# A CIN recommendation kernel: seven fields of both tiles by TensorE look-up, shorter VectorE instructions, gathers issued in twos

## The chip, the cores and the metric

The kernel runs on the 8 cores of one Trainium2 chip. The batch of 2048 rows is split evenly, 256 rows a core, and the cores don't talk to each other. The metric is the device time of the slowest core in microseconds (us). Each core has TensorE (PE), VectorE (DVE), ScalarE (ACT), GpSimd (POOL) and a queue that issues DMAs (SP).

## What is computed

Each of 26 integer ids of a row picks a 32-wide row of its own table. The 26 rows make `e`; two layers of products over field pairs (CIN) are summed over the 32 columns, and a three-layer network ends in one number a row.

```python
e  = stack([tbl_f[ids[:, f]] for f in range(26)], axis=1)     # 2048 x 26 x 32
x1 = einsum('bik,bjk,hij->bhk', e, e, W1) + b1                # 128 channels
x2 = einsum('bik,bjk,hij->bhk', x1, e, W2) + b2
z  = concatenate([x1, x2], axis=1).sum(-1)                    # 2048 x 256
h  = relu(concatenate([z, dense_ctx], 1) @ W_top1 + b_top1)   # 512
y  = relu(h @ W_top2 + b_top2) @ W_top3
```

The tables have 1000, 1250, 12500 or 125000 rows. All is float32.

## The kernel before

A core handles its 256 batch rows as two tiles (`NTILE`) of 128. The fields are sorted by table size and cut into groups A (8 fields), B (8) and C (10).

**Fetching the rows.** Most fields of a tile are fetched by GpSimd: one indirect DMA (a *gather*) for each field and tile, line 384, which reads 128 table rows of 128 bytes to `rows[n]`. They stand in GpSimd's queue one after the other, with no wait among them: tile 0 in the order B, A, C, then tile 1 in the order A, B, C (`XREADY`, line 255). The 1000-row tables of the first fields are not gathered: their rows are looked up by TensorE as products of a one-hot matrix (`onehot`, line 488, built by VectorE from ids that TensorE spreads, line 833) with the table, split in three bf16 parts (lines 499 and 501). `HOT = (7, 4)` says how many fields of each tile go that way: 7 of tile 0 and 4 of tile 1. So there are 52 - 11 = 41 gathers, 19 for tile 0 (8 of B, 1 of A, 10 of C) and 22 for tile 1 (4 of A, 8 of B, 10 of C).

**What a tile does.** For each group VectorE waits for the group's gathers, transposes `rows` to `x` (lines 431 and 432), and multiplies pairs of fields to `prod` (`within`, line 442, and `across`, line 453). ScalarE copies `x` to a block diagonal matrix `diag` (`spread`, line 579). Both write with a step of a whole 128-column block between neighbouring elements (256 words in `prod`, 108 in `diag`). TensorE then multiplies `prod` by `diag` in four `quarter`s (lines 752 and 757), and ScalarE saves the sums. `z` (line 768) multiplies them by `weights`, and `h1`, `h2` and `y` are the network on top.

**The weights.** `weights` depends on no ids. TensorE multiplies W2 with the symmetric part of W1 (`v_sum`, line 700, 26 results `V`, saved by ScalarE at line 637), VectorE adds the symmetric halves of `V` (lines 412, 420, 522 and 526: trains of short additions of 8 to 160 elements and two of 640), and TensorE transposes the result (`turn`, line 727). The weights of the network (`wt1`, `wt1d`, `wt2`, over 1 MB) overwrite `w2`, and so the SP queue loads them when the last `v_sum` is done (lines 348 to 351).

**Order.** Every engine's order is written out by hand in its block; semaphores link them. C of tile 1 is the last group to be gathered. After it come the last transposes, the first piece of `spread(1, 2)`, the four quarters of tile 1 with the network of tile 0 between them, and `z(1)` to `y(1)`.

Of the kernel before, what the change touches and what calls it, by code (L numbers as in the profile page):

```python
# [35 lines left out]
P = 128  # L36
# [22 lines left out]
HOT = (7, 4)  # L59
# [8 lines left out]
assert NHOT <= NA and NHOT <= 2 * HOT_BANK and NU <= 3 * BANK and all(ROWS_OF[f] == HP * HCH for f in FIELDS[:NHOT])  # L68
# [57 lines left out]
XA = 0  # L126
# [6 lines left out]
V_FIRST, V_SECOND = 13, 14  # L133
# [35 lines left out]
def build(nc, t):  # L169
    with ExitStack() as ctx:  # L170
# [96 lines left out]

        def sums_ps(n, q):

            return sum_ps[(n + q) % 2]  # L270
# [37 lines left out]
        def part(i):  # L308

            return table[0:HP, i * NCH * K:(i + 1) * NCH * K]  # L310

        def upper(i):
            return view(table16, 0, HP, i * NCH * K * 2 + 1, [[2, NCH * K]])
# [12 lines left out]
        def ids_ps(bank):  # L326

            return (gen[1][:, :], sum_ps[0][:, 2 * BANK:], sum_ps[1][:, 2 * BANK:])[bank]
# [34 lines left out]
        def _(pool):  # L363
# [15 lines left out]
            pool.wait_ge(index_in, 16)  # L379
            for n in range(NTILE):  # L380
                for g in XREADY[n]:
                    f0, m = GROUPS[g]
                    for f in range(max(f0, HOT[n]), f0 + m):
# [3 lines left out]
                        ).then_inc(gathered[n][g], 16)  # L387

        @block.vector
        def _(dve):  # L390
# [45 lines left out]
            def p(first, count, row, dims):  # L436
                return view(prod, 0, P, first * 2 * P + row, dims + [[2 * P, count]])

            def xs(n, first, count, slot, dims):
                return view(x[n], 0, P, slot * G + first, dims + [[1, count]])  # L440
# [11 lines left out]

            def across(n):

                mul(p(0, G, P, [[NB, NA], [1, NB]]), xs(n, 0, G, XA, [[G, NA], [0, NB]]), xs(n, 0, G, XB, [[0, NA], [G, NB]]), ALU.mult)  # L455
# [36 lines left out]
            for u in range(U):  # L492
                last = nc.vector.memset(view(diag, u * K, (u + 1) * K, u * COL0 + NF, [[U * COL0, G]]), 1.0)
            last.then_inc(diag_set, 1)

            nc.vector.memset(view(prod, 0, P, ONE0, [[2 * P, G]]), 1.0)
# [4 lines left out]
            add(part(2), part(1), upper(1), ALU.subtract).then_inc(part_ready, 1)  # L501
# [3 lines left out]
            within(0, 1)  # L505
            add_hot(0)
            transposes(0, 0)
            within(0, 0)
# [3 lines left out]
            add_hot(1)  # L512

            dve.wait_ge(v_saved, C0)
            done = symmetric(A0, NA, B0, NB) + symmetric(B0, NB, A0, NA)
            transposes(0, 2)
            for piece in range(PIECES):
                within(0, 2, *last_groups(piece)).then_inc(prod_ready, 1)
            dve.wait_ge(v_saved, NF)
            done += symmetric(A0, NA, C0, NC) + symmetric(B0, NB, C0, NC)  # L520
            ab_c = v(C0, VAB, [(1, 0, NC), (0, NB, NA), (0, 1, NB)])
            add(ab_c, ab_c, v(B0, VC, [(0, 1, NC), (0, NC, NA), (1, 0, NB)]), ALU.add).then_inc(v_added, 1)
            dve.wait_ge(v_added, done + 1)
            symmetric_rest(A0, NA, C0, NC)
            symmetric_rest(B0, NB, C0, NC)
            add(view(v_abc, 0, P, 0, [[NABP, NC], [NB, NA], [1, NB]]), ab_c,
                v(A0, VC + NA * NC, [(0, 1, NC), (1, 0, NA), (0, NC, NB)]), ALU.add).then_inc(v_ready, 1)
            done += 1 + symmetric(C0, NC, A0, NAB)
# [13 lines left out]
            within(1, 0)  # L542
            within(1, 1)
# [25 lines left out]
        def _(act):  # L569
# [9 lines left out]
            def spread(n, g, first=0, count=G):  # L579
# [3 lines left out]
                for u in range(U):  # L583
                    last = nc.scalar.copy(view(diag, u * K, (u + 1) * K, (first * U + u) * COL0 + f0, [[1, m], [U * COL0, count]]),  # L584
                                          view(x[n], u * K, (u + 1) * K, SLOT_OF[f0] * G + first, [[G, m], [1, count]]))
# [69 lines left out]
            for piece in range(1, PIECES):  # L655
                spread_last(0, piece)
            for turn in range(TURNS_W1):
                save_weights(act, nc.scalar.copy, turn)
            for q in range(2):
                save_block0(0, q)  # L660
# [275 lines left out]
```

## Time and profile before

| | |
|---|---|
| time, median of 3 runs | 116.57 us (114.18 to 138.13) |
| time of the profiled execution | 114.05 us |
| its slowest core (4), first to last instruction | 112.0 us |
| busy there: PE, DVE, ACT, POOL | 84.9, 60.2, 54.3, 59.9 us |
| gathers | 41, one at a time on GpSimd |
| last gather starts | 73.65 us |
| TensorE idle while the last gathers run | 68.3 to 78.2 us |

All figures are of core 4 of the profiled execution where no other core is named. 2.05 us of the time (114.05 - 112.0) lie outside the span. An instruction of GpSimd that issues a gather is busy while it writes the descriptors; the data land later.

### The profile page before, as it was taken

How to read it: one execution, taken by the hardware profiler on the slowest of the kernel's cores; microseconds unless marked ns; L12 is line 12 of the kernel's file. 1: busy time of each engine (PE TensorE's matmuls, PEld its weight loads, DVE VectorE, ACT ScalarE, POOL GpSimd, SP SyncE). 2: the span in 40 equal slices, each digit the busy share in tenths (PEclk: the TensorE clock that was granted, in tenths of full speed). 3: DMA queues.
4: the chain of work that ended last, by engine and by line, in shares of the span. 5: the costliest groups of instructions: out<-in, count | busy, mean ns of one | idle time of the engine just before them, and what ended most of it. 6: DMA issues, size and time to landing. Idle time of an engine off the chain costs nothing.

```text
span 111.9 us, 1752 instructions; the slowest of 8 cores (106.6 to 112.0 us)
## 1 busy us (share of the span) xinstructions
PE 85.6 (77%) x677; PEld 74.8 (67%) x677; DVE 59.9 (54%) x151; ACT 54.4 (49%) x114; POOL 60.6 (54%) x51
## 2 busy tenths in 40 slices
PE   6729999995900079999899992002999999999993
PEld 4525568862600079999899991002999998999990
DVE  5497938999800599999879991009402012200021
ACT  5703678579700299368559930007844635300231
POOL 5788787789877787788878797730000000000000
PEclk9995999999998555899999999955569999999999
DMA  1899920000058200000010200000000000020000
GB/s 19 198 271 241 326 70 17 6 15 0 9 126 278 18 12 9 15 6 12 6 17 13 34 6 10 14 12 0 0 0 6 0 0 0 6 29 0 0 0 0
DMA packets 3345, 5.04 MB, mean 45 GB/s; under 512 B 1173, under 2 KB 2173, under 8 KB 3338
## 3 DMA queue, kind: packets, MB, share of 16 engines
q1 hardware_dynamic: 2026, 4.26, 13.7%
q0 software_dynamic: 1312, 0.67, 4.6%
q8 instruction: 5, 0.08, 0.3%
q14 instruction: 2, 0.02, 0.1%
HBM read 4.77 MB, written 0.00 MB: 43 GB/s over the span
## 4 chain that ended last, share of the span: by engine, by line
POOL 50%; PE 29%; issue 11%; DMA 4%; POOLq 2%; ACT 1%; DVE 1%
POOL rows L384 50%; PE sum_ps L752 8%; PE gen L768 7%; PE sum_ps L757 5%; POOLq L170 2%; DMA rows<-tbl,index 2%; PE sum_ps L802 2%; PE sum_ps L790 2%; PE gen L802 2%; PE gen L790 2%; DMA index<-ids 2%; ACT diag L584 1%; PE sum_ps L786 1%; PE gen L821 1%; DVE x L431 0%
## 5 line engine op out<-in xcount | busy, mean ns | idle before, releaser
L384 POOL DMA_INDIRECT rows<-tbl,index x41 | 59.1, 1441 | 12.6 <-issue 12.2
L752 PE MATMUL sum_ps<-diag,prod 128*128 128x108 f32 x128 | 19.9, 314 | 18.9 <-ACT diag L584 18.9
L752 PEld LDWEIGHTS sum_ps<-diag,prod 128*128 128x128 f32 x128 | 18.5, 227 | 19.5 <-ACT diag L584 10.2
L584 ACT COPY diag<-x 32x256 f32<-32x256 f32 (+2 forms) x32 | 18.5, 578 | 19.6 <-DVE x L432 19.2
L700 PE MATMUL sum_ps<-V,w_sb 128*128 128x352 f32 x52 | 18.3, 505 | 4.1 <-DMA w_sb<-w 2.7
L700 PEld LDWEIGHTS sum_ps<-V,w_sb 128*128 128x128 f32 x52 | 10.4, 207 | 10.8 <-issue 4.3
L637 ACT COPY V<-sum_ps 128x352 f32<-128x352 f32 x26 | 11.3, 456 | 8.6 <-PE sum_ps L700 6.9
L446 DVE TENSOR_TENSOR prod<-x 128x1024 f32<-128x1024 f32 (+2 forms) x8 | 13.9, 1751 | 0.2
L757 PE MATMUL sum_ps<-diag,prod 128*80 128x64 f32 x128 | 12.7, 256 | 0.0
L757 PEld LDWEIGHTS sum_ps<-diag,prod 128*80 128x80 f32 x128 | 12.4, 175 | 0.0
L431 DVE STREAM_TRANSPOSE x<-rows 128x256 f32<-128x256 f32 (+1 forms) x6 | 2.8, 463 | 17.7 <-DMA rows<-tbl,index 17.7
L594 ACT COPY sums_all<-sum_ps 128x864 f32<-128x864 f32 x6 | 5.3, 879 | 5.7 <-PE sum_ps L752 5.7
L768 PE MATMUL sum_ps<-sums_all,weights 128*128 128x128 f32 (+1 forms) x66 | 7.6, 277 | 0.0
L768 PE MATMUL gen<-sums_all,weights 128*128 128x128 f32 (+1 forms) x66 | 7.6, 277 | 0.0
L455 DVE TENSOR_TENSOR prod<-x 128x2048 f32<-128x2048 f32 x2 | 7.5, 3766 | 0.0
L768 PEld LDWEIGHTS sum_ps<-sums_all,weights 128*128 128x128 f32 (+1 forms) x66 | 7.4, 192 | 0.1
L768 PEld LDWEIGHTS gen<-sums_all,weights 128*128 128x128 f32 (+1 forms) x66 | 7.4, 192 | 0.1
L412 DVE TENSOR_TENSOR V<-V 128x40 f32<-128x40 f32 (+19 forms) x42 | 7.0, 251 | 0.0
L554 DVE TENSOR_SCALAR h_sb<-sum_ps,small_sb 128x128 f32<-128x128 f32 x2 | 0.7, 350 | 10.9 <-PE sum_ps L790 10.8
L420 DVE TENSOR_TENSOR V<-V 128x40 f32<-128x40 f32 (+18 forms) x37 | 5.8, 237 | 0.1
L605 ACT COPY sums_all<-sum_ps 64x192 f32<-64x192 f32 x8 | 2.5, 312 | 6.7 <-PE sum_ps L757 6.7
L474 DVE COPY sums_all<-sum_ps 128x432 f32<-128x432 f32 x4 | 2.4, 605 | 4.9 <-PE sum_ps L752 4.9
(84 smaller groups left out, 91.0 us busy)
## 6 DMA issues: line engine op xcount, KB each, us to landing
w_sb<-wt SPq DMA_DIRECT2D x2, 512.0 KB, 4.5
weights<-table SPq DMA_DIRECT2D x1, 784.0 KB
rows<-tbl,index POOLq DMA_INDIRECT x41, 3.2
w_sb<-w SPq DMA_DIRECT2D x2, 256.0 KB, 7.0
w_sb<-w SPq DMA_DIRECT2D x1, 448.0 KB, 10.2
w_sb<-w SPq DMA_DIRECT2D x1, 384.0 KB, 9.7
w_raw<-w SPq DMA_DIRECT2D x1, 352.0 KB, 4.2
w_sb<-w SPq DMA_DIRECT2D x1, 320.0 KB, 9.2
```

The lines of the kernel that those rows point to most:

```text
L384: pool.indirect_dma_start(out=rows[n][:, f * K:(f + 1) * K], out_offset=None, in_=t[f"tbl_{FIELDS[f]}"], in_offset=bass.IndirectOffsetOnAx ...
L412: add(out, out, v(f0 + j, at + i * step_f, [(0, step_m, m), (1, step_f, count)]), ALU.add).then_inc(v_added, 1)
L420: last = add(out, out, v(f0 + i, at + j * step_f, [(0, step_m, m), (1, step_f, count)]), ALU.add)
L446: last = mul(p(first, count, row, [[m, shifts], [1, m]]), xs(n, first, count, slot, [[0, shifts], [G, m]]), xs(n, first, count, slot, [[G, ...
L455: mul(p(0, G, P, [[NB, NA], [1, NB]]), xs(n, 0, G, XA, [[G, NA], [0, NB]]), xs(n, 0, G, XB, [[0, NA], [G, NB]]), ALU.mult)
L584: last = nc.scalar.copy(view(diag, u * K, (u + 1) * K, (first * U + u) * COL0 + f0, [[1, m], [U * COL0, count]]), view(x[n], u * K, (u + 1 ...
L594: nc.scalar.copy(view(sums[n], 0, R0, at, [[TILE, COL0], [BANKG * U, 2], [1, BANKG * U]]), view(sums_ps(n, q), 0, R0, 0, [[1, COL0], [BANK ...
L637: nc.scalar.copy(V[:, m * VL:(m + 1) * VL], v_ps(m)).then_inc(v_saved, 1)
L700: nc.tensor.matmul(v_ps(m), w2[:, m * H:(m + 1) * H], V[:, W1S:W1S + VL], start=True, stop=True).then_inc(v_summed, 1)
L752: last = nc.tensor.matmul(ps[0:R0, o:o + U * COL0], prod[:, lhs:lhs + R0], diag[:, rhs:rhs + U * COL0], start=True, stop=True)
L757: last = nc.tensor.matmul(ps[0:R1, o:o + U * COL1_READ], prod[:, lhs + P:lhs + P + R1], view(diag, 0, P, rhs + C0 - COL1_PAD, [[COL0, U], ...
L768: return nc.tensor.matmul(out, weights[0:r, c * H:(c + 1) * H], values, start=start, stop=stop)
```

## The change

- `HOT = (7, 7)`: three more fields of tile 1 are looked up. 14 look-ups of 128 ids, 38 gathers (19 for each tile).
- From the tenth gather on, GpSimd waits ahead of every second gather until the gather just issued has landed (`FREE, BUNCH = 9, 2`): 15 waits.
- `prod` and `diag` are laid out so that two neighbouring groups of rows alternate word by word. VectorE and ScalarE write two neighbouring words at a time, and TensorE reads every second word.
- `within` of groups A and B runs in two halves, `across` in four quarters, the table's parts and the sums of 640 in 7 and 2 pieces.
- TensorE's look-ups alternate with `v_sum`, unit by unit; VectorE's additions to `V` that need 18 results move ahead of `add_hot(0)`, and `add_hot(1)` behind group C of tile 0; `quarter(0, 0)` moves ahead of the first two `turn`s.

```diff
-HOT = (7, 4)
+HOT = (7, 7)
-V_FIRST, V_SECOND = 13, 14
+V_FIRST = 13
+FREE, BUNCH = 9, 2
+        def prod_columns(g, first, count):
+            pair, odd = pairs(g)
+            return view(prod, 0, P, (pair * 2 * P + first) * 2 + odd, [[2, count]])
...
+            issued, landing = 0, None
             for n in range(NTILE):
                 for g in XREADY[n]:
                     f0, m = GROUPS[g]
-                    for f in range(max(f0, HOT[n]), f0 + m):
+                    first = max(f0, HOT[n])
+                    for f in range(first, f0 + m):
+                        if issued >= FREE and (issued - FREE) % BUNCH == 0:
+                            pool.wait_ge(*landing)
                         pool.indirect_dma_start(
...
+                        issued, landing = issued + 1, (gathered[n][g], 16 * (f - first + 1))
...
             def p(first, count, row, dims):
-                return view(prod, 0, P, first * 2 * P + row, dims + [[2 * P, count]])
+                return view(prod, 0, P, first * 2 * P + 2 * row, [[2 * step, n] for step, n in dims] + [[4 * P, count // 2], [1, 2]])
...
+            def within_halves(n, g):
+                within(n, g, 0, G // 2)
+                return within(n, g, G // 2, G // 2)
             def across(n):
-                mul(p(0, G, P, ...), xs(n, 0, G, XA, ...), xs(n, 0, G, XB, ...), ALU.mult)
+                for first in range(0, G, QG):
+                    mul(p(first, QG, P, ...), xs(n, first, QG, XA, ...), xs(n, first, QG, XB, ...), ALU.mult)
...
-            add(part(1), part(0), upper(0), ALU.subtract).then_inc(part_ready, 1)
+            for f in range(NHOT):
+                last = add(field_part(1, f), field_part(0, f), upper(0, f), ALU.subtract)
...
             transposes(0, 1)
-            within(0, 1)
+            within_halves(0, 1)
+            dve.wait_ge(v_saved, C0)
+            done = symmetric(A0, NA, B0, NB) + symmetric(B0, NB, A0, NA)
             add_hot(0)
```

GpSimd's queue from the constants on, before: all gathers follow each other (`rows<-tbl,index` is a gather).

```order
L374 IOTA first_row 128x1
L377 MEMSET diag 128x540
L384 DMA rows<-tbl,index 128x32 [waits index_in]
L384 DMA rows<-tbl,index 128x32 x40
L170 UNCONDITIONAL_BRANCH
```

And now, down to the second gather of tile 1's group B (`gathered0a` counts the landings of tile 0's group A, and so on):

```order
L405 DMA rows<-tbl,index 128x32 [waits index_in]
L405 DMA rows<-tbl,index 128x32 x8
L405 DMA rows<-tbl,index 128x32 [waits gathered0a]
L405 DMA rows<-tbl,index 128x32
L405 DMA rows<-tbl,index 128x32 [waits gathered0c]
L405 DMA rows<-tbl,index 128x32
```

The pair with one wait ahead of it goes on to the end, 15 waits in all; the last wait has one gather behind it.

VectorE's queue from the table's parts to the first sums of look-ups, before:

```order
L499 TENSOR_TENSOR weights<-weights 125x1792 [waits table_in]
L501 TENSOR_TENSOR weights<-weights 125x1792 [waits part_ready]
L431 STREAM_TRANSPOSE x<-rows 128x256 [waits gathered0b]
L432 STREAM_TRANSPOSE x<-rows 128x96
L446 TENSOR_TENSOR prod<-x 128x32x32 [waits x_ready0]
L449 TENSOR_TENSOR prod<-x 128x4x32
L462 TENSOR_REDUCE rows<-gen 128x160 [waits looked_up]
```

And now at the same place:

```order
L527 TENSOR_TENSOR weights<-weights 125x256 [waits table_in]
L527 TENSOR_TENSOR weights<-weights 125x256 x6
L531 TENSOR_TENSOR weights<-weights 125x256 [waits part_ready]
L531 TENSOR_TENSOR weights<-weights 125x256 x6
L453 STREAM_TRANSPOSE x<-rows 128x256 [waits gathered0b]
L454 STREAM_TRANSPOSE x<-rows 128x96
L468 TENSOR_TENSOR prod<-x 128x32x8x2 [waits x_ready0]
L471 TENSOR_TENSOR prod<-x 128x4x8x2
L468 TENSOR_TENSOR prod<-x 128x32x8x2
L471 TENSOR_TENSOR prod<-x 128x4x8x2
L434 TENSOR_TENSOR V<-V 128x8x8 [waits v_saved]
```

The long instructions came apart into pieces of 256 and 512 elements, and 16 additions to `V` took the place behind them.

## Rows read from the trace of the kernel before

**Rows 1.** Core 4's chain that ended last, in time order: start us, us, what.

```profile
0.75 2.95 DMA index<-ids
3.70 0.28 issue
3.98 1.10 POOL rows L384
...
72.40 0.94 POOL rows L384
73.34 0.30 issue
73.65 2.35 DMA rows<-tbl,index
...
77.80 0.34 ACT diag L584
...
78.19 3.75 PE sum_ps L752 x16
```

**Rows 2.** Windows, gathers alone: stretch, length, GpSimd busy (count), clock, DMA share, GB/s.

```profile
3.90:17.70 13.80, 11.19 (x9) 1.00 0.79 215
17.70:74.70 57.00, 47.23 (x32) 0.89 0.15 31
```

**Rows 3.** The same for the stretch of VectorE's additions to V.

```profile
42.70:56.00 13.30, 11.03 (x7) 0.91 0.07 10
```

**Rows 4.** GpSimd's timeline: start us, us, what, count, idle before.

```profile
16.66 0.94 POOL L384 DMA_INDIRECT rows<-tbl,index  x1 [0.30 <-issue]
17.91 0.94 POOL L384 DMA_INDIRECT rows<-tbl,index  x1 [0.30 <-issue]
...
25.23 3.51 POOL L384 DMA_INDIRECT rows<-tbl,index  x1 [0.30 <-issue]
```

**Rows 5.** VectorE's timeline, same columns.

```profile
24.29 3.73 DVE L455 TENSOR_TENSOR prod<-x 128x2048 f32<-128x2048 f32 x1
...
38.24 0.51 DVE L431 STREAM_TRANSPOSE x<-rows 128x320 f32<-128x320 f32 x1 [7.21 <-DMA rows<-tbl,index]
...
42.05 2.38 DVE L412 TENSOR_TENSOR V<-V 128x80 f32<-128x80 f32 x16
...
51.25 3.78 DVE L420 TENSOR_TENSOR V<-V 128x56 f32<-128x56 f32 x23
```

**Rows 6.** Groups by shape, VectorE: busy us, mean ns | idle before.

```profile
L446 DVE TENSOR_TENSOR prod<-x 128x1024 f32<-128x1024 f32 x4 | 7.9, 1970 | 0.1
L455 DVE TENSOR_TENSOR prod<-x 128x2048 f32<-128x2048 f32 x2 | 7.5, 3758 | 0.0
L499 DVE TENSOR_TENSOR weights<-weights 125x1792 f32<-125x1792 f32 x1 | 2.0, 2026 | 0.2 <-issue 0.2
```

**Rows 7.** Core 2, line 384 from 68.2 us, then from 31.3 to 36 us: landings.

```profile
DMA to landing us min/median/max: 2.3/2.3/2.4
DMA to landing us min/median/max: 2.5/3.9/4.9
```

**Rows 8.** SP's timeline: the first load of the network's weights.

```profile
31.53 0.33 SPq L349 DMA_DIRECT2D w_sb<-wt  x1
```

**Rows 9.** Windows, all engines: PE, PEld, DVE, ACT, POOL busy (count), TensorE's clock.

```profile
68.30:75.90 7.60, 0.00 (x0) 0.00 (x0) 0.00 (x0) 0.00 (x0) 4.77 (x6) 0.77 0.09 13
78.20:81.90 3.70, 3.70 (x18) 3.70 (x19) 1.78 (x2) 3.02 (x6) 0.00 (x0) 0.50 0.00 0
```

**Rows 10.** TensorE's timeline: five look-ups of tile 0, then tile 1's second quarter.

```profile
18.04 1.91 PE L708 MATMUL gen<-weights,sums_all 125*128 125x96 bf16 x40
...
85.11 1.93 PE L752 MATMUL sum_ps<-diag,prod 128*128 128x108 f32 x16
86.88 1.29 PE L757 MATMUL sum_ps<-diag,prod 128*80 128x64 f32 x16
88.01 2.00 PE L802 MATMUL gen<-h_sb,w_sb 128*128 128x128 f32 x16
```

More of the change, by code:

```diff
@@ L67 @@
 HOT_BANK = BANK // (PARTS * K)
-assert NHOT <= NA and NHOT <= 2 * HOT_BANK and NU <= 3 * BANK and all(ROWS_OF[f] == HP * HCH for f in FIELDS[:NHOT])
+assert NHOT <= NA and NHOT <= 2 * HOT_BANK and NU <= 4 * BANK and all(ROWS_OF[f] == HP * HCH for f in FIELDS[:NHOT])
 def tri(n):
@@ L266, in last_groups, with pairs, diag_columns @@
             return lo, hi - lo
+        def pairs(g):
+            return g // 2, g % 2
+        def prod_columns(g, first, count):
+            pair, odd = pairs(g)
+            return view(prod, 0, P, (pair * 2 * P + first) * 2 + odd, [[2, count]])
+        def diag_columns(g, first, dims):
+            pair, odd = pairs(g)
+            return view(diag, 0, P, (pair * U * COL0 + first) * 2 + odd, [[2 * step, count] for step, count in dims])
         def sums_ps(n, q):
@@ L540, in _ @@
             transposes(1, 1)
[L542 to L543 removed]
+            within_halves(1, 0)
+            within_halves(1, 1)
             dve.wait_ge(summed[1], NQ)
@@ L656, in _ @@
                 spread_last(0, piece)
+            save_block0(0, 0)
+            save_block1(0, 0)
             for turn in range(TURNS_W1):
                 save_weights(act, nc.scalar.copy, turn)
-            for q in range(2):
-                save_block0(0, q)
-                save_block1(0, q)
+            save_block0(0, 1)
+            save_block1(0, 1)
             save_block0(0, 2)
@@ L748, in quarter @@
                     block, g = step // QG, step % QG
-                    lhs, rhs = (q * QG + g) * 2 * P, (q * QG + g) * U * COL0
+                    at = q * QG + g
                     if block == 0:
                         o = g // BANKG * BANK + g % BANKG * U * COL0
-                        last = nc.tensor.matmul(ps[0:R0, o:o + U * COL0], prod[:, lhs:lhs + R0], diag[:, rhs:rhs + U * COL0], start=True, stop=True)
+                        last = nc.tensor.matmul(ps[0:R0, o:o + U * COL0], prod_columns(at, 0, R0), diag_columns(at, 0, [[1, U * COL0]]), start=True, stop=True)
                         if g == BANKG - 1 and q == NQ - 1:
@@ L756, in quarter @@
                         o = 2 * BANK + g * U * COL1_READ
-                        last = nc.tensor.matmul(ps[0:R1, o:o + U * COL1_READ], prod[:, lhs + P:lhs + P + R1],
-                                                view(diag, 0, P, rhs + C0 - COL1_PAD, [[COL0, U], [1, COL1_READ]]), start=True, stop=True)
+                        last = nc.tensor.matmul(ps[0:R1, o:o + U * COL1_READ], prod_columns(at, P, R1),
+                                                diag_columns(at, C0 - COL1_PAD, [[COL0, U], [1, COL1_READ]]), start=True, stop=True)
                     if g == QG - 1:
@@ L842, in _ @@
             pe.wait_ge(part_ready, 2)
-            look_up(0)
-            v_sum(V_FIRST, V_SECOND)
-            look_up(1)
-            v_sum(V_SECOND, NF)
+            for unit in range(len(UNITS)):
+                look_up(unit)
+                if V_FIRST + unit < NF:
+                    v_sum(V_FIRST + unit, V_FIRST + unit + 1)
+            pe.wait_ge(hot_saved, 1)
+            pe.wait_ge(v_saved, NF - 2)
+            quarter(0, 0)
             pe.wait_ge(hot_saved, NTILE)
```

71 lines of the change are left out of this document (38 added, 33 removed).

## The prediction

> **What bounds it now.** I read the chain of waits of the slowest core first, then the gathers by stretch, then GpSimd's and VectorE's timelines side by side. The chain shows one gather after the other on GpSimd, from 3.98 us to the last at 73.65, whose data land 2.35 us later, at 76.00; then transposes, ScalarE's first piece of `diag`, and TensorE from 78.19 to the end [rows 1]. In between nothing else is on the path: TensorE, VectorE and ScalarE are idle from 68.3 to 75.9 [rows 9]. So the time is that of the last landing, plus a tail of 112.0 - 76.0 = 36.0 us, plus 2.05 us outside the span.
>
> A gather that nothing holds up takes 0.94 us, and the next starts 0.30 later: 17.91 - 16.66 = 1.25 us a gather [rows 4]. The 32 gathers from 17.7 us on were busy for 47.23 us [rows 2] where 32 x 0.945 = 30.2 would do: 17.0 us are stalls. The first nine have 11.19 - 8.5 = 2.7 more [rows 2]. The stalls come from VectorE. The gather that started at 25.23 ended at 28.74 [rows 4], 0.72 us after the 2048-element product that ran from 24.29 to 28.02 [rows 5], and 0.7 us is what a free gather has left after its first 0.2. Short instructions hold gathers up too: in the stretch of additions to `V`, whose instructions take about 0.15 us each [rows 5], 7 gathers were busy 11.03 us [rows 3], which is 11.03 / 7 - 0.945 = 0.63 us of stall each.
>
> **The change, part by part.**
>
> *Three gathers fewer.* 3 x 1.25 = 3.7 us off the queue. What replaces them (three more look-ups, a longer one-hot matrix) lies ahead of 32 us on TensorE and VectorE, with the gathers still running: it costs nothing on the path as long as the last landing is where the end hangs.
>
> *Fifteen waits.* A waited gather starts after its predecessor's landing, not after its issue. The last five gathers of core 2 landed 2.3 us (median) after their start [rows 7], on core 4 it is 2.35 [rows 1]. From a landing to the start of a gather it was 0.28 us, by the first one, which waits for the index [rows 1]. So a waited gather comes 2.35 + 0.28 = 2.63 us after the one before it, not 1.25: 1.38 us more, and 15 x 1.38 = 20.7 us. A pair takes 1.25 + 2.63 = 3.88 us. Queued behind the wait on GpSimd are only further gathers; what waits for those is VectorE's `transposes` of each group. Nothing covers this, since the gathers are the path.
>
> *Landings under load.* Between 31.3 and 36 us the same measure is 2.5 to 4.9 us, median 3.9 [rows 7], behind the network's weights, which SP starts to load at 31.53 [rows 8]. Before the change nobody waited on those single landings. Now one or two waits fall in there, for up to 2.6 us each; I take 2.0 us in all. That load hangs on the last `v_sum`, which stays near 31 us: 14 look-ups and 13 results are the same work for TensorE as now, plus three look-ups of 1.91 / 5 = 0.38 us [rows 10], less some waits for ScalarE.
>
> *Shorter VectorE instructions.* Before, a product into `prod` costs (3758 - 1970) / 1024 = 1.75 ns an element; the subtraction with contiguous output has 2026 / 1792 = 1.13 ns [rows 6]. With two neighbouring words at a time I take 1.1, between the two: 512 elements in about 0.6 us, where there were 2.0 and 3.8 us in one piece. A gather that meets such an instruction waits 0.6 at most. The additions to `V` are the same number in the same kind of train, some 2 us of it near 24 us and 13 us (42.05 to 55.03 [rows 5]) behind group C; I keep 0.63 us for each gather there. In those 13 us, with 3.88 + 1.3 us a pair, start about six: 3.8 us. Some ten more meet products, reductions and copies, at 0.25 each (half a short instruction, bounds 0 and 0.6): 2.5 us. The other thirteen fall where VectorE is idle. So the stalls after the ninth gather go from 17.0 to 6.3 us, the load included to 8.3. The first nine keep 2.7: the one-hot instructions get longer by 1792 / 1408, the table's parts shorter, both back to back.
>
> The Trainium skill ("SBUF — State Buffer", Door 1: The DMA port swizzle) says that an access runs at full rate if at least two hits fall in each 16-byte line. By it, pairs of words are enough for VectorE and ScalarE to write at the contiguous rate; the 1.13 ns row agrees as far as contiguous goes, and a step of two words would cost TensorE nothing. No row here has TensorE reading float32 at that step.
>
> *Tail.* ScalarE's four copies for the first piece (0.34 us each, the last at 77.80 [rows 1]) get a little shorter: 0.3 us off. The first quarter runs at half clock after the idle stretch (0.50, the 1.2 GHz level, against 0.77 as the mean of the idle stretch itself [rows 9]), 3.75 us for line 752 against 1.93 later [rows 1, 10]; TensorE is idle there as before, so this stays. Four quarters at TensorE's new step of two words: I take no change, bounds below.
>
> *Other work that moves.* Group C of tile 0 lands at 19.3 + 4 x 3.88 + 1.25 + 2.35 + 3.5 of stalls = about 42 us, not 38.2 [rows 5], and tile 0's work ends some 4 us later than 68.3 [rows 9], still 12 us ahead of the new last landing. The moved `quarter(0, 0)`, `turn`s, `add_hot`s and additions are all under that cover; if it were gone, they would cost those 4 us. Group B of tile 1 lands near 64 us, and its 7 us of products end long before 84.
>
> *Sum.* Ninth gather at 16.7, tenth at 16.7 + 2.63 = 19.3, the last (28 later) at 19.3 + 14 x 3.88 + 8.3 = 81.9, its landing at 84.3, against 76.0: +8.3. Or by terms: -3.7 + 20.7 - 17.0 + 8.3 = +8.3. With the tail +8.0: 114.05 + 8.0 = **122.0 us**. The profiled execution's 114.05 is 2.2% below the median of 116.57 of the runs shown; against that median it would be +4.7%. I stay with the profiled execution and its 7%.
>
> **The rivals.**
>
> *The stalls all but vanish (not slower).* If short instructions let each gather in at once and the load is not met, the landing is 84.3 - 8.3 = 76.0, and the time 113.7: no change. Only if the first nine lose their 2.7 too is it 111.0, faster by 2.7%. The point from which it decides is 2.5 us of stalls and load together for "same" to turn into "slower". For it: the long instructions are gone. Against it: 0.63 us a gather in trains of 0.15 us instructions [rows 3, 5], and those trains stay.
>
> *Heavier gathers.* All 29 gathers after the ninth stall by 0.63 (18.3 us) and the load costs 2.6: 114.05 - 3.7 + 20.7 - 17.0 + 20.9 - 0.3 = 134.7. Against it: VectorE will be idle for a good part of a longer queue. Half-way it is 128. If the long products are not what holds the gathers up, the stalls stay at 17.0 x 29 / 32 = 15.4 us whatever their length: 114.05 - 3.7 + 20.7 - 17.0 + 15.4 + 2.0 - 0.3 = 131.2. The gather that ends 0.72 us after the 2048-element product speaks against that [rows 4, 5]; 0.03 of the chance below is for it. The Trainium skill ("SBUF — State Buffer", Who interferes with whom) infers that a `tensor_tensor` takes only the read side of the port that it shares with GpSimd and leaves the writing of descriptors alone, which would make this rival the true one; the trace as read here disagrees, with 3.51 us for that gather.
>
> *TensorE pays for the step of two words.* A quarter at full clock lasts 88.01 - 85.11 = 2.90 us [rows 10]. If that doubles, the four in the tail cost 4 x 2.9 = 11.6 us more: 133.6. It starts to matter at 10% a quarter (1.2 us).
>
> *The waits are free.* If gathers landed before the next could be issued, the waits would do nothing: 101 us. Ruled out by 2.35 against 1.25.
>
> **How the numbers follow.** The forecast, 118 to 126, has 0.60. Few stalls, 109 to 116.3, has 0.22: 0.16 within 2% of 114.05 and 0.06 below; 2% is about what a measurement of this kernel can tell. Between 116.3 and 118 lies 0.05. Heavier gathers or a slower TensorE, above 126, have 0.13. Faster 0.06, same 0.16, slower 0.78. The range that leaves out about 2 in 10 is 115 to 127.
>
> **What the next profile would show.** Gathers in pairs, the second 1.25 us after the first, the next 2.6 after that, where VectorE is idle: right on the waits; about 1.25 throughout: wrong. A median gather near 0.95 us with none above 2: right on the short products. Gathers of about 1.6 us beside the additions to `V`: right on the trains; 0.95 there: the first rival. Products of 512 elements at 0.6 us: right on the pairs; 1.0: wrong. Line 791 (was 752) at 1.8 to 1.9 us per eight products at full clock: TensorE doesn't pay. The last landing near 84 us. The prediction is wrong if that is before 78 us, or if the tail from it is not 35 to 36 us.

## The result and the profile after

| | before | after |
|---|---|---|
| time, median of 10 runs each | 119.61 us | 123.66 us (122.26 to 124.37) |
| ratio, 95% interval | | 1.0812 [1.0726, 1.0899] |
| time of the profiled execution | 114.05 us | 125.29 us |
| its slowest core | 4: 112.0 us | 5: 123.3 us |
| last gather starts, lands there | 73.65, 76.00 us | 84.01, 86.37 us |
| same on core 2 of after | | 82.17, 84.53 us |

The kernel is slower by 8.1%. Five of the ten executions of the kernel before took 122.65 to 140.83 us, in a slower state of the chip; the ratio leaves them out, so it isn't 123.66 / 119.61.

The page of the kernel after, in parts: the span, each engine's busy time, the shares of the chain that ended last, and the costliest group on GpSimd (busy us, mean ns | idle before it).

```profile
span 123.3 us, 1834 instructions; the slowest of 8 cores (116.9 to 123.3 us)
...
PE 89.1 (72%) x704; PEld 77.4 (63%) x704; DVE 56.1 (46%) x180; ACT 49.9 (40%) x115; POOL 46.5 (38%) x48
...
DMA 39%; PE 27%; POOL 21%; issue 10%; ACT 1%; DVE 1%; POOLq 0%
...
L405 POOL DMA_INDIRECT rows<-tbl,index x38 | 45.0, 1184 | 37.5 <-DMA rows<-tbl,index 31.3
```

GpSimd was the path before and still is, but it now works 46.5 us instead of 59.9 and stands idle for landings 31.3 us. Its timeline on core 5 shows the pairs (start us, us, what, idle before), beside [rows 4]:

```profile
13.09 1.17 POOL L405 DMA_INDIRECT rows<-tbl,index  x1 [0.27 <-issue]
16.60 1.13 POOL L405 DMA_INDIRECT rows<-tbl,index  x1 [2.35 <-DMA rows<-tbl,index]
18.00 0.94 POOL L405 DMA_INDIRECT rows<-tbl,index  x1 [0.27 <-issue]
20.66 0.94 POOL L405 DMA_INDIRECT rows<-tbl,index  x1 [1.72 <-DMA rows<-tbl,index]
...
33.47 0.94 POOL L405 DMA_INDIRECT rows<-tbl,index  x1 [0.27 <-issue]
39.42 0.94 POOL L405 DMA_INDIRECT rows<-tbl,index  x1 [5.01 <-DMA rows<-tbl,index]
40.63 2.11 POOL L405 DMA_INDIRECT rows<-tbl,index  x1 [0.27 <-issue]
45.08 2.31 POOL L405 DMA_INDIRECT rows<-tbl,index  x1 [2.33 <-DMA rows<-tbl,index]
47.66 3.77 POOL L405 DMA_INDIRECT rows<-tbl,index  x1 [0.27 <-issue]
...
59.85 0.94 POOL L405 DMA_INDIRECT rows<-tbl,index  x1 [0.27 <-issue]
63.91 0.94 POOL L405 DMA_INDIRECT rows<-tbl,index  x1 [3.12 <-DMA rows<-tbl,index]
```

18.00 to 20.66 is the waited step, 2.66 us. From the gather at 33.47 to the waited one at 39.42 it is 5.95 us instead of 2.66, and the idle time before 63.91 is 3.12 us instead of 1.7. At both times SP loads something: the network's weights at the first, 30 KB of sums at the second (SP's timeline, same columns):

```profile
33.61 0.43 SPq L367 DMA_DIRECT2D w_sb<-wt  x1
61.85 0.88 SPq L373 DMA_DIRECT2D sums_all<-s_c  x1
```

VectorE's timeline at the same time (start us, us, what) answers to [rows 5]:

```profile
40.53 1.40 DVE L468 TENSOR_TENSOR prod<-x 128x1200 f32<-128x1200 f32 x1
...
42.88 2.39 DVE L434 TENSOR_TENSOR V<-V 128x80 f32<-128x80 f32 x16
45.20 1.36 DVE L556 TENSOR_TENSOR V<-V 128x320 f32<-128x320 f32 x2
...
52.26 3.84 DVE L442 TENSOR_TENSOR V<-V 128x56 f32<-128x56 f32 x23
```

The gather at 40.63 took 2.11 us beside the product of 1200 elements. Those at 45.08, 47.66 and 54.51 took 2.31, 3.77 and 2.42 us beside the additions to `V` and the sums of 640. The one at 53.10 lies wholly within the train of 23 additions and took 1.14; the one at 54.51 meets the rest of that train and two transposes behind it. So an addition has no fixed price. Where VectorE is idle, a gather takes 0.94.

Windows of the gathers alone on core 2, a core of median length (stretch, length, GpSimd busy (count), clock, DMA share, GB/s), beside [rows 2]:

```profile
3.00:14.50 11.50, 8.78 (x9) 1.00 0.90 264
16.40:83.50 67.10, 34.41 (x29) 0.83 0.11 25
```

29 x 0.945 = 27.4, so 7.0 us of stalls are left after the ninth gather (8.2 on core 5, 5.9 to 8.3 on all cores), where core 4 had 17.0 (13.6 to 17.1). The window from 3.00 cuts 0.2 us off the first gather, which starts at 2.81, so the first nine have 0.5 us of stalls now (0.4 to 1.0 on all cores) and had 2.7 before (2.5 to 3.6).

VectorE's products by shape (busy us, mean ns | idle before) answer to [rows 6]:

```profile
L468 DVE TENSOR_TENSOR prod<-x 128x512 f32<-128x512 f32 x8 | 5.5, 688 | 0.1
L468 DVE TENSOR_TENSOR prod<-x 128x1200 f32<-128x1200 f32 x2 | 2.8, 1402 | 0.0
```

(1402 - 688) / (1200 - 512) = 1.04 ns an element instead of 1.75. And the end of core 5's chain (start us, us, what) beside [rows 1]:

```profile
84.01 2.36 DMA rows<-tbl,index
86.39 0.51 DVE x L453
...
87.13 0.26 ACT diag L621
...
88.25 3.75 PE sum_ps L791 x16
92.00 2.11 PE sum_ps L796 x16
94.11 1.99 PE gen L829 x16
96.10 1.87 PE sum_ps L791 x16
97.97 1.18 PE sum_ps L796 x16
```

The tail is 123.3 - 86.37 = 36.9 us, where it was 36.0. On core 2 it is 121.2 - 84.53 = 36.7.

### The profile page after: what moved, and what is told of

Its sections match the earlier page's. It is cut to its first block, busy times and chain, and to the rows that moved or that the text cites. A ratio compares the mean times of both kernels' runs of the same rounds, so it can differ in the third digit from the quotient of the medians.

```text
span 123.3 us, 1834 instructions; the slowest of 8 cores (116.9 to 123.3 us)
## 1 busy us (share of the span) xinstructions
PE 89.1 (72%) x704; PEld 77.4 (63%) x704; DVE 56.1 (46%) x180; ACT 49.9 (40%) x115; POOL 46.5 (38%) x48
## 4 chain that ended last, share of the span: by engine, by line
DMA 39%; PE 27%; POOL 21%; issue 10%; ACT 1%; DVE 1%; POOLq 0%
DMA rows<-tbl,index 39%; POOL rows L405 20%; PE sum_ps L791 8%; PE gen L807 6%; PE sum_ps L796 5%; PE sum_ps L841 2%; PE gen L829 2%; PE sum_ps L829 1%; PE gen L841 1%; PE sum_ps L825 1%; ACT diag L621 1%; PE gen L860 1%; DVE x L453 0%; POOL diag L393 0%; DVE h_sb L596 0%
## 5 line engine op out<-in xcount | busy, mean ns | idle before, releaser
L405 POOL DMA_INDIRECT rows<-tbl,index x38 | 45.0, 1184 | 37.5 <-DMA rows<-tbl,index 31.3
L791 PE MATMUL sum_ps<-diag,prod 128*128 128x108 f32 x128 | 20.5, 316 | 27.0 <-ACT diag L621 27.0
L791 PEld LDWEIGHTS sum_ps<-diag,prod 128*128 128x128 f32 x128 | 19.1, 229 | 27.6 <-ACT diag L621 19.1
L621 ACT COPY diag<-x 32x256 f32<-32x256 f32 (+2 forms) x32 | 13.7, 428 | 32.6 <-DVE x L454 32.2
L738 PE MATMUL sum_ps<-V,w_sb 128*128 128x352 f32 x52 | 20.7, 523 | 2.6 <-DMA w_sb<-w 1.4
L738 PEld LDWEIGHTS sum_ps<-V,w_sb 128*128 128x128 f32 x52 | 9.8, 211 | 6.7 <-issue 3.6
L468 DVE TENSOR_TENSOR prod<-x 128x512 f32<-128x512 f32 (+2 forms) x12 | 9.5, 788 | 0.2
L746 PEld LDWEIGHTS gen<-weights,sums_all 125*128 125x128 bf16 x80 | 4.6, 97 | 3.2 <-issue 2.2
L515 DVE TENSOR_SCALAR sums_all<-from_row 125x1792 bf16<-125x1792 f16 x8 | 4.9, 687 | 0.9 <-issue 0.9
```

The lines of the kernel that those rows point to most:

```text
L405: pool.indirect_dma_start(out=rows[n][:, f * K:(f + 1) * K], out_offset=None, in_=t[f"tbl_{FIELDS[f]}"], in_offset=bass.IndirectOffsetOnAx ...
L468: last = mul(p(first, count, row, [[m, shifts], [1, m]]), xs(n, first, count, slot, [[0, shifts], [G, m]]), xs(n, first, count, slot, [[G, ...
L515: last = nc.vector.tensor_scalar(onehot[0:HP, c * NU:(c + 1) * NU], from_row[0:HP, :], float(c), None, ALU.is_equal)
L621: last = nc.scalar.copy(view(diag, u * K, (u + 1) * K, first * U * COL0 + 2 * (u * COL0 + f0), [[2, m], [2 * U * COL0, count // 2], [1, 2] ...
L738: nc.tensor.matmul(v_ps(m), w2[:, m * H:(m + 1) * H], V[:, W1S:W1S + VL], start=True, stop=True).then_inc(v_summed, 1)
L791: last = nc.tensor.matmul(ps[0:R0, o:o + U * COL0], prod_columns(at, 0, R0), diag_columns(at, 0, [[1, U * COL0]]), start=True, stop=True)
```

## The experiments

Theory A, with which I went on: the path is GpSimd's queue; each wait costs about 1.4 us, VectorE's instructions stall gathers by their length and count, and the rest comes from landings under load. It was to be told from two others. In the first the waits cost little and something else in the change is slow (layout, order, more look-ups). In the second the length of VectorE's instructions has nothing to do with the stalls. All times are medians with the lowest and highest. The kernel before took 115.3, 114.75, 115.8 and 123.58 us on the chips of the four groups of runs. A ratio is given where there is one. Where a variant is compared with the kernel after, its 123.66 us comes from another group of runs.

### How many waits

`e_bunch4` waits ahead of every fourth gather, `e_bunch1` of every one, `e_nowait` of none.

```diff
-FREE, BUNCH = 9, 2
+FREE, BUNCH = 9, 4      # e_bunch4: 8 waits
+FREE, BUNCH = 9, 1      # e_bunch1: 29 waits
+FREE, BUNCH = 99, 2     # e_nowait: none
```

> The changed kernel with a wait ahead of every fourth gather from the tenth on: 8 waits instead of 15. Theory: 7 x 1.38 = 9.7 us less, less some 1 to 2 us of stalls that come back: 114 to 117 us. Rival (a wait costs only where it meets the load of the weights or VectorE's work, not each time): 120 us or more.

> The changed kernel with a wait ahead of every gather from the tenth on: 29 waits instead of 15. Theory: 14 x 1.38 = 19.3 us more, less 1 to 3 us of stalls, since fewer gathers fall in VectorE's trains: 139 to 143 us. Rival (the landing latency is partly hidden): 130 us or less.

> The changed kernel with its 15 waits on landings taken out, all else kept. Theory (the waits are the loss): a waited gather comes 2.6 us after the one before it instead of 1.25, so 15 x 1.38 = 20.7 us go, and about 3.5 us of landings under the load of the network's weights with them; gathers follow each other faster and so meet more of VectorE's work, which gives 3 to 5 us back. 101 to 106 us. Rival (the loss is elsewhere: TensorE reading every second word, or the three more look-ups): 118 us or more.

`e_bunch4` took 113.96 us (112.85 to 118.92): 9.7 less for 7 waits fewer, 1.39 a wait. `e_bunch1` took 144.94 (143.3 to 147.35), ratio 1.2603 [1.2396, 1.281]: 21.3 more for 14 waits, 1.52 each, a little above what was expected. GpSimd's idle time on core 2 while it waited for landings (us, times), of `e_bunch4` and then of `e_bunch1`:

```profile
  DMA rows<-tbl,index: 16.3, 8
```

```profile
  DMA rows<-tbl,index: 53.7, 29
```

Of each such wait 0.3 us would pass anyway. The price of a wait, 1.4 to 1.5 us, holds over 8, 15 and 29 of them.

`e_nowait` did not do what was expected: 135.68 us (134.58 to 138.68), slower than with 15 waits. Spans and granted clocks of its cores:

```profile
core 2: 94.7 us, clock 0.982
...
core 4: 128.4 us, clock 0.841
...
core 7: 132.6 us, clock 0.820
```

Die 0 (cores 0 to 3) does what the theory says, and better: 93 to 97 us in all six executions. The four cores of die 1 take 128 to 137. Windows of all engines for 11 us of core 7 and of core 2 (length, PE, PEld, DVE, ACT, POOL busy (count), clock, DMA share, GB/s), the first of core 7:

```profile
40.00:51.00 11.00, 0.95 (x4) 0.42 (x4) 0.00 (x0) 2.33 (x5) 8.08 (x9) 0.50 0.10 14
...
40.00:51.00 11.00, 8.54 (x68) 8.27 (x68) 9.63 (x46) 5.73 (x12) 9.17 (x7) 0.85 0.07 10
```

TensorE of core 7 did 4 matmuls where that of core 2 did 68. Its timeline (start us, us, what, idle before) says what it waited for:

```profile
42.48 0.24 PE L746 MATMUL gen<-weights,sums_all 125*128 125x96 bf16 x1 [2.66 <-issue]
45.40 0.24 PE L746 MATMUL gen<-weights,sums_all 125*128 125x96 bf16 x1 [2.68 <-issue]
...
55.59 0.26 PE L746 MATMUL gen<-weights,sums_all 125*128 125x96 bf16 x1 [0.48 <-issue]
```

For nothing that the profile shows: the matmuls of one look-up come 2.9 us apart. Beside them GpSimd issues a gather every 1.21 us, from 20.2 us on with no stall at all. It starts its last at 49.3 us, and some 5 us after the landing of that one TensorE is dense again. Its `v_sum` ends at 71 us and on die 0 at 33; on the other cores of die 1 it ends at 67 to 71. The half clock of that stretch doesn't cause it: a matmul takes 0.24 us at it, and 2.66 us pass idle. The rows show the two things side by side. Which of them brings on the other, the next runs have to tell.

### Is it the gathers' rate, or the order of TensorE's work?

`e_nowait_grouped` has no waits and does TensorE's look-ups in two blocks, as the kernel before does, instead of in turn with `v_sum`.

```diff
-            for unit in range(len(UNITS)):
-                look_up(unit)
-                if V_FIRST + unit < NF:
-                    v_sum(V_FIRST + unit, V_FIRST + unit + 1)
+            for unit in range(HOT[0]):
+                look_up(unit)
+            v_sum(V_FIRST, V_FIRST + 1)
+            for unit in range(HOT[0], len(UNITS)):
+                look_up(unit)
+            v_sum(V_FIRST + 1, NF)
```

> The changed kernel without waits, and with TensorE's look-ups in two blocks as before (7, one weight product, 7, then the other twelve) instead of one by one between the products. Theory A (the slow issue on one die is brought on by gathers at full rate, whatever TensorE's order): one die at 125 us or more, the other at 94 to 98 us, as without waits. Theory D (the alternation of bf16 look-ups with float32 products brings it on): all cores at 94 to 98 us, a time near 99 us.

140.35 us (140.18 to 146.54), with the same split: the median core of die 0 takes 96.2 us, that of die 1 136.8. The alternation of look-ups and `v_sum` isn't the cause.

Then I took the waits out of one tile only.

```diff
-  if issued >= FREE and (issued - FREE) % BUNCH == 0:
+  if issued >= FREE and (issued - FREE) % BUNCH == 0 and issued < 19:   # e_waits_tile0: 5 waits
+  if issued >= FREE and (issued - FREE) % BUNCH == 0 and issued >= 19:  # e_waits_tile1: 10 waits
+  if issued >= FREE and (issued - FREE) % (BUNCH if issued < 19 else 4) == 0:  # e_pace_2_4: 10 waits
```

> The changed kernel with its waits among tile 0's gathers alone: 5 of them, none from the twentieth gather on. In the run without any wait the cores of one die took 95 us, those of the other 128 to 133, with TensorE issuing single matmuls 2 to 3 us apart during the weight products and look-ups. Theory A (gathers at full rate beside TensorE's weight products and look-ups bring that on; a wait costs 1.4 us elsewhere too): both dies alike, 10 waits less, 108 to 112 us. Theory B (it comes from gathers at full rate at any time): one die at 125 us or more. Theory C (waits in tile 1 cost nothing): 120 us or more on both dies.

> The changed kernel with its waits among tile 1's gathers alone: 9 or 10 of them, none in tile 0. Theory A (gathers at full rate beside TensorE's weight products and look-ups bring the slow issue on): one die with TensorE issuing 2 to 3 us apart before 40 us, slowest core 125 us or more, the other die near 109 us. Theory B' (it needs the full rate from the tenth gather to the last): both dies near 109 us.

> The changed kernel with a wait ahead of every second gather in tile 0 and of every fourth in tile 1: 5 and 5 waits. Theory: 5 waits less than the changed kernel at 1.4 to 1.5 us each and no slow issue on TensorE, since the waits of tile 0 stay: 115 to 117 us with all cores alike. Rival (where waits are sparse one die's TensorE slows down): 120 us or more with one die behind.

`e_waits_tile0` took 115.49 us, where 108 to 112 was expected, with a wide scatter (110.18 to 124.03): three executions of six at 110 to 112.5, below all of the kernel before, three at 118 to 124. In its profile, of the execution of 110.18 us, TensorE's `v_sum` is over by 33.5 us on every core and the spans are 101.7 to 108.1 us; there five waits, all in tile 0, keep both dies even. In the three long executions one or two cores of die 1 take 115.7 to 122.0 us and the others 101 to 111. No trace of such an execution was kept, so it isn't shown that these waits always prevent the crawl. Cores 2 and 3, the longest in the profile, have a TensorE clock of 0.81 in the tail, beside 1.00 on the other six in the same stretch (columns as above, first core 3, then core 0):

```profile
70.00:80.00 10.00, 10.00 (x88) 10.00 (x87) 1.55 (x4) 5.61 (x13) 0.00 (x0) 0.81 0.01 2
...
70.00:80.00 10.00, 9.45 (x93) 9.26 (x92) 3.48 (x8) 6.68 (x17) 0.00 (x0) 1.00 0.01 2
```

`e_waits_tile1` took 116.18 (115.83 to 118.59), ratio 1.0154 [1.0066, 1.0241]. On die 1 TensorE crawls again and ends `v_sum` at 45 to 55 us against 33 on die 0. So gathers at full rate in tile 0 are enough to bring the crawl on. The time isn't the 125 us that I had expected. I read this so that tile 1's gathers come late through their own waits and hide the lateness; no run separates the two. `e_pace_2_4` took 115.89 (114.39 to 117.84), ratio 1.0137 [0.9982, 1.0293], as expected: 5 waits fewer, 7.8 us less.

### Waits alone, and the hot fields

`e_before_waits` is the kernel before with the same wait rule, 16 waits for its 41 gathers. `e_hot74` is the kernel after with the kernel before's `HOT`, 41 gathers as well.

```diff
--- before.py
+++ e_before_waits.py
-                    for f in range(max(f0, HOT[n]), f0 + m):
+                    first = max(f0, HOT[n])
+                    for f in range(first, f0 + m):
+                        if issued >= 9 and (issued - 9) % 2 == 0:
+                            pool.wait_ge(*landing)
--- after.py
+++ e_hot74.py
-HOT = (7, 7)
+HOT = (7, 4)
```

> The kernel before with the waits alone: ahead of the tenth gather and of every second one from there, 16 waits among its 41 gathers; long VectorE instructions, old layout and 7 and 4 look-ups stay. Theory: 16 x 1.38 = 22 us more, 3.5 us of load, and the stalls of 17 us fall to some 10, since a slower queue leaves VectorE idle for longer: 130 to 136 us. Rival (the short instructions give nothing, the stalls stay): 138 us or more.

> The changed kernel, waits and all, with 7 and 4 look-ups as before, so 41 gathers and 16 waits. Theory: three gathers more at 1.25 us and one wait more at 1.38 are 5.1 us, one more of which may meet VectorE: 128 to 130 us. Rival (the three extra look-ups cost about what their gathers did): 124 us or less.

`e_before_waits`: 136.43 us (136.01 to 137.62), ratio 1.1937 [1.1819, 1.2054], just above what was expected. Its stalls after the ninth gather fell from 17 to 41.40 - 32 x 0.945 = 11.2 us on core 2. A queue that stands still more often can meet fewer long products; that this is the reason is argued, not tested (columns as for the gathers' windows above):

```profile
17.20:94.50 77.30, 41.40 (x32) 0.79 0.11 23
```

`e_hot74`: 130.66 us (129.33 to 131.31), ratio 1.1498 [1.1334, 1.1663]. So by the medians three gathers with a wait among them cost 7.0 us, 1.9 more than expected. The profiled executions don't bear the excess out: they differ by 129.33 - 125.29 = 4.0 us, and the median core starts its last gather 4.7 us later. With that the change splits by the medians: waits on the old kernel +21; the new layout, the short instructions and the new order together take back 5.8 (136.43 - 130.66), and the three look-ups 4 to 7 more.

### The length of VectorE's instructions and the layout

`e_oldlayout` is the kernel after with `prod` and `diag` written as before, in the same short pieces. `e_long` keeps the new layout and joins the pieces to 1024 and 2048 elements. `e_nowait_long_old` does both and has no waits.

```diff
# e_oldlayout, and part of e_nowait_long_old
-            return view(prod, 0, P, (pair * 2 * P + first) * 2 + odd, [[2, count]])
+            return view(prod, 0, P, g * 2 * P + first, [[1, count]])
...
-                return view(prod, 0, P, first * 2 * P + 2 * row, [[2 * step, n] for step, n in dims] + [[4 * P, count // 2], [1, 2]])
+                return view(prod, 0, P, first * 2 * P + row, dims + [[2 * P, count]])
# e_long, and part of e_nowait_long_old
-                within(n, g, 0, G // 2)
-                return within(n, g, G // 2, G // 2)
+                return within(n, g)
...
-                for first in range(0, G, QG):
+                for first in range(0, G, G):
# e_nowait_long_old
-FREE, BUNCH = 9, 2
+FREE, BUNCH = 99, 2
```

> The changed kernel, waits and all, with the layout of before for prod and diag (neighbouring groups a whole block apart, TensorE reading contiguous words). Theory: products cost 1.75 ns an element again (a 512-element product about 0.9 us), ScalarE's spreads 0.67 us, which gives 1 to 2 us of stalls and tail; against it TensorE's quarters get 0.15 us shorter each, 0.6 in the tail: 124 to 126 us. Rival (reading every second word costs TensorE more than the layout gives elsewhere): 122 us or less.

> The changed kernel, waits and all, with the products of groups A and B in one instruction (1024 elements) and across in one (2048), new layout. Theory: a gather that meets them waits up to 1.2 and 2.3 us instead of 0.6; four to eight gathers do, 2 to 3 us: 125 to 127 us. Rival (behind waits VectorE's length hardly matters): 123 to 124 us.

> The changed kernel without waits, with the layout of before and with products of 1024 and 2048 elements. Theory (long instructions are what made the stalls of the kernel before; they hold each gather that meets them): stalls after the ninth gather 11 to 14 us on an undisturbed die instead of 6 to 8, spans there 99 to 103 us. Rival (the stalls fell for another reason): 94 to 97 us there. If long VectorE instructions break the gathers' full rate often enough, the slow issue on one die comes less often than without them.

`e_oldlayout`: 125.0 us (124.66 to 128.47), ratio 1.0913 [1.0809, 1.1016]; its interval overlaps that of the kernel after. Stalls on core 2 34.50 - 27.4 = 7.1 us, as with the new layout. TensorE's second quarter is faster with the old layout, though; core 2's chain:

```profile
94.41 1.77 PE sum_ps L789 x16
96.18 1.13 PE sum_ps L794 x16
```

against 1.87 and 1.17: the step of two words costs TensorE 0.14 us a quarter at full clock, 5%.

`e_long`: 126.13 us (122.85 to 127.99), and no stalls more than with short pieces: on core 2 the 29 gathers are busy for 33.76 us in the same stretch, 6.4 us of stalls, and on all cores it is 6.0 to 7.9. By my theory it was to be 2 to 3 us more than the 7.0 of the kernel after. Its median is above that of the kernel after, but the spans of the profiled cores (median 120) are those of the kernel after, so I read no difference in time from it, though the median lies in the range that I had expected. Behind waits, neither the length of the products alone nor the layout alone makes a difference that these runs can tell.

`e_nowait_long_old`: 139.73 us (138.86 to 140.87), die 1 again at 132 to 138. Die 0 is what can be compared with `e_nowait`: 102 to 105 us instead of 95, and core 2's gathers of `e_nowait` and then of this kernel in their windows:

```profile
14.60:60.00 45.40, 35.52 (x29) 0.96 0.21 39
```

```profile
14.00:70.00 56.00, 44.20 (x29) 0.97 0.16 36
```

44.20 - 35.52 = 8.7 us more of stalls, 16.8 in all: nearly the 17.0 of the kernel before. On the four cores of die 0 it is 13.7 to 16.8 us against 6.2 to 8.1. The products there take 1965 and 3762 ns. So strided writes in long pieces do make the larger part of the stalls, both together, in a queue without waits. I did not try either of them alone without waits.

### The load, and the trains of additions

`e_noload` leaves out the loads of the network's weights, `e_tinyadds` makes each of the 79 additions to `V` one element long.

```diff
# e_noload
-            sp.dma_start(wt1, t["wt1"]).then_inc(top_in, 16)
-            sp.dma_start(wt1d, t["wt1d"]).then_inc(top_in, 16)
-            sp.dma_start(wt2, t["wt2"]).then_inc(top_in, 16)
# e_tinyadds
-  out = v(m0, PAIR_ROW[f0] + d * n + i, [(1, 0, m), (0, 1, count)])
+  out = v(m0, PAIR_ROW[f0] + d * n + i, [(1, 0, 1), (0, 1, 1)])
```

> The changed kernel, waits and all, without the three loads of the network's weights (the network then multiplies by what was in the buffer, so the output is not the reference's). Theory: in the profile of the changed kernel the waited gather behind these loads comes 5.8 to 6.0 us after the one before it instead of 2.6; without them this is gone, 3 us less: 119 to 121 us. Rival (the landing was late for another reason, the 8 cores' own gathers for one): 122 us or more.

> The changed kernel, waits and all, with each of VectorE's 79 short additions to V cut to one element (left out is most of the symmetric sum, so the output is not the reference's); the two of 640 in halves stay. Theory (trains of short additions hold gathers up): of the 6 to 8 us of stalls after the ninth gather some 4 go, and the time with them: 118 to 120 us. Rival (the stalls there are GpSimd's own and VectorE has no part in them): 123 us.

`e_noload`: 122.61 us (122.22 to 123.89), ratio 1.0846 [1.0707, 1.0986]. The late landing is gone; core 2's chain there, and then that of the kernel after on core 2:

```profile
33.02 2.29 DMA rows<-tbl,index
...
36.82 2.39 DMA rows<-tbl,index
```

```profile
33.81 5.53 DMA rows<-tbl,index
```

Yet the time falls by 1 us, not by the 3.2 of that landing, and stays where the rival had it. On core 2 other landings came later in return: its tenth gather starts at 17.43, not 16.51, and the one at 23.38 waits 3.48 us. A wait for a normal landing leaves GpSimd idle for 1.68 us. In the kernel after, the 14 waits behind the tenth gather add up to 2.7 to 5.5 us more than that (median of the cores 4.1), and without the loads to 0.6 to 2.4 more (median 1.4); the median core starts its last gather at 79.6 us, not at 82.2. So about 2.7 us hang on these loads, and the remaining 1.4 do not. `e_tinyadds`: 122.22 us (121.06 to 123.92), ratio 1.0758 [1.061, 1.0906]. On core 2 the stalls fall from 7.0 to 32.81 - 27.4 = 5.4 us (3.6 to 5.4 on all cores, where they were 5.9 to 8.3), where I had expected some 4 us to go. The 5.4 are no work of one-element additions. A gather that lies among 16 of them takes the free 0.94 us (core 2, GpSimd's and then VectorE's timeline):

```profile
22.53 0.94 POOL L405 DMA_INDIRECT rows<-tbl,index  x1 [2.74 <-DMA rows<-tbl,index]
...
21.85 1.22 DVE L434 TENSOR_TENSOR V<-V 128x1 f32<-128x1 f32 x16 [2.75 <-ACT V L674]
```

Of the 5.4, 4.0 lie beside products and 1.4 in two gathers that also meet the sums of 640, which this variant leaves long. The kernel after has 3.4 us beside additions and sums on core 2; so the additions' length counts, and nothing shows that their number alone holds a gather up. In both cases the gain in time is 1 to 1.5 us and no larger than what these runs can tell apart, so the two terms are told by the rows and not by the times.

## Why the prediction was right in kind and short in size

Forecast 122.0 us, +7.0% on the profiled execution of before; measured 123.66, ratio 1.0812 [1.0726, 1.0899]. The step that failed is **landings under load** ("I take 2.0 us in all"): it was about 4.9 us on core 5 and 4.4 on core 2. Core 5, the slowest of the profiled execution (125.29 us), closes the sum: its last gather starts at 84.01, forecast 81.9, so +2.1 = -2.7 (tenth gather at 16.60, not 19.3) + 1.9 (stalls 8.2, not 6.3) + 2.9 (late landings). The tail adds 1.2. On core 2 it is +0.3 = -2.8 + 0.7 + 2.4, and its last landing at 84.53 lies beside the forecast 84.3. That is luck: the tenth gather came nearly as much too early as the landings came too late. The prediction's own sign of being wrong, a tail that is not 35 to 36 us, has come true.

- *Waits: right.* 2.66 us from a gather to the waited one, forecast 2.63; the waits' price by the time is 1.39 and 1.52 us over 8 and 29 of them, forecast 1.38. "The waits are free" is refuted on the time, with a turn that I didn't see: without waits one die does the kernel in 95 us, below that rival's 101, and the other can't.
- *Load: wrong.* One wait fell on a landing of 5.69 us, 3.3 above normal (2.0 to 3.7 on all cores), outside the 2.6 that I had as the most. That this landing is the load's is shown (`e_noload`: 2.39 in its place). The prediction put nothing for late landings elsewhere, and there were some: on core 5 1.4 us at the wait before 63.91 (3.12 idle instead of 1.7) and 0.7 at the landing of the gather of 40.63. These make 5.4, and 0.5 comes back elsewhere, most of it because the gap behind a gather is 0.27 us there, not 0.30. SP's load of 30 KB at 61.85 us falls together with the second of them, but no run takes it away; in `e_noload` it is there, at 61.91 on core 2, and the wait that it meets is a normal 1.66. What makes these other landings late is open.
- *First nine gathers: wrong, the other way.* "The first nine keep 2.7" of stalls: they kept 0.5 on core 2 and 0.9 on core 5, and the ninth started at 13.18 and 13.09, not at 16.7. Some 1.1 to 1.3 us of this is the base that I took: core 4 of before issued its first gather at 3.98 us, the other seven cores at 2.7 to 3.0, all eight of after at 2.7 to 2.9. The rest is stalls; the first rival's rider, that these would go as well, came nearly true. But the tenth waited 2.3 us for a landing amid the load of `w2` (264 GB/s, DMA share 0.90), 3.3 us after the ninth, and gave 0.7 back. The table's parts as short pieces are what changed there; it wasn't tried alone.
- *Stalls 17.0 to 6.3: right in the size of the drop, short by 0.7 (core 2) to 1.9 (core 5).* On core 5 the part beside the additions and the sums of 640 was under-sized: four gathers from 45.08 to 54.51 lost 5.9 us, 0.2 to 2.8 each, where I had six at 0.63, 3.8 in all. (A stretch of 13 us at 3.88 + 1.3 a pair holds five, not six.) On core 2 this part was 3.4, and the products took 3.6 instead of 2.5. The mean of [rows 3] had hidden how much the stalls of one train differ. "None above 2 us" was wrong, 3.77 occurred. Why the drop happens is narrower than I wrote: behind waits, neither the length nor the layout alone matters (`e_long`, `e_oldlayout`); without waits, both undone bring the 17 back (`e_nowait_long_old`). With the waits alone the old kernel has 6 us of stalls less (`e_before_waits`).
- The Trainium skill ("SBUF — State Buffer", Who interferes with whom) infers what the rival with 131.2 us needs, that a `tensor_tensor` leaves the writing of descriptors alone. The 8.7 us between `e_nowait` and `e_nowait_long_old` on core 2 speak against it for long strided products.
- *Pairs of words: right on VectorE* (1.04 ns, forecast 1.1; 688 ns for 512, forecast 600, since each instruction has 688 - 512 x 1.04 = 156 ns to itself), right on ScalarE, whose copies in the tail take 0.26 us where they took 0.34 [rows 1], *and a little wrong on TensorE*: 0.14 us a quarter, some 0.4 for the three at full clock, where I took nothing. The rule of the Trainium skill ("SBUF — State Buffer", Door 1: The DMA port swizzle), by which the step of two words is free to read, is off by these 5% (2.90 us a quarter against 3.04), and the point from which I said it would matter, 10%, wasn't reached.
- *Tail: 36.9 us on core 5, 36.7 on core 2, forecast 35.7.* Besides the 0.4, more of it ran at half clock: 0.6 us in `quarter`'s second part and 0.15 behind it. Windows of core 5 (columns as above), beside [rows 9]:

```profile
88.20:91.90 3.70, 3.65 (x17) 3.65 (x18) 1.13 (x2) 2.35 (x6) 0.00 (x0) 0.50 0.00 0
91.90:93.90 2.00, 2.00 (x17) 2.00 (x16) 0.00 (x0) 0.88 (x1) 0.00 (x0) 0.50 0.03 8
```

The second part (line 796) took 2.11 us at 1.2 GHz, against 1.18 at 2.4 GHz; in the kernel before its first call took 1.50 on core 4. "This stays" missed that. TensorE had been idle for 18.9 us, not 10, but the longer idle time isn't the reason. Cores 0 and 2 of the same profile were idle for 16.9 and 16.8 us, and the same products took 1.33 and 2.28 us (TensorE's timeline, core 0, then core 2; it counts 0.2 us more for such a group than the chain, which has the 2.11):

```profile
91.42 1.33 PE L796 MATMUL sum_ps<-diag,prod 128*80 128x64 f32 x16
...
89.97 2.28 PE L796 MATMUL sum_ps<-diag,prod 128*80 128x64 f32 x16
```

In `e_bunch4` core 5 was idle for 7.8 us and took 2.31. When the clock comes back is not explained, and differs from core to core.

- *Three gathers fewer: not refuted.* 7.0 us by the medians of `e_hot74`, 4.0 to 4.7 by the profiles, with a wait among them; by my terms 3.7 + 1.4 = 5.1.

No variant is shown to beat the kernel before. `e_bunch4` (113.96 us beside 115.3), `e_pace_2_4` (ratio 1.0137) and `e_waits_tile0` (115.49 beside 114.75) can't be told from it; `e_waits_tile0` has the shortest single time of all, 110.18 us, but scatters up to 124.

## What to carry to other kernels

A wait for a single landing costs the landing less the time to the next issue (here 1.4 us), each time, and it exposes every slow landing that nobody stood behind before. So allow for late landings along the whole queue, not only beside the one large load. Before a queue is made faster or slower, look at who else is quick or slow with it: here the same queue without waits was the best kernel on one die and among the worst on the other, which only the list of cores shows. Price stalls from the single gathers and what each of them meets, on more than one core, and not by a mean over a stretch. And take the base of a sum from a core whose start is that of the others.

## What I had not expected of the hardware

- TensorE's issue slows to one matmul in 2.9 us on the four cores of one die, while GpSimd issues gathers every 1.21 us without a pause; with waits in tile 0 alone it is gone in the one profile. It came with every layout, length and order tried without waits, always on die 1. What the queues share is not shown, so the cause is open. The kernel before also has executions at 138 to 145 us, in which one or two single cores take 136 to 143 us and the others 107 to 115; that they are the same thing is my guess, and no run shows it.
- A mean granted clock of 0.81 on cores 2 and 3 in the tail of `e_waits_tile0`, with TensorE busy for all of 10 us on core 3, beside 1.00 on cores 0 and 1 of the same die.
- How long TensorE runs on at half clock after an idle stretch differs between cores with the same idle time: 1.33 and 2.28 us for the same 16 products.
- A gather's landing takes 2.3 us from the start of its issue, and took 5.5 and 5.7 on cores 2 and 5 while 1 MB of weights came in.
- A gather among 16 additions of one element takes the free 0.94 us, while beside one train of 23 longer ones one gather lost 0.2 us and the next, which reached into the transposes behind it, 1.5.
